# A fused attention and expert kernel on eight cores: weight loads cut into 40 and paced, filler products regrouped, and a new order on every engine

## What was changed

There are three parts.

The weights are loaded piece by piece, 40 loads instead of 18, into 40 tiles. A load waits until the load four before it has landed, so at most four weight loads are on their way. The first seven loads keep their sizes, and the order of the DMAs on SP stays as it was.

`filler` now makes one product for each call. There were 12 in 6 calls; now there are 9, each of which is a call of its own. The six that stood before the first `qk` (four before the first transposition, two behind it) are gone, three stand between `att_transposed(0)` and `projection(0)`, and the others are spread between `values(0)` and `up(0, 0)`.

The orders of ACT, POOL, DVE and PE are rewritten. No computation is added or dropped beside the fillers.

```diff
-LOAD_AT = [col for col in PIECE_AT if col < AT_ROUTED] + list(range(AT_ROUTED, WCOLS, SLICE)) + [WCOLS]
-LOADS = len(LOAD_AT) - 1
+AHEAD = 4
...
-        load_in = sems("load_in", LOADS)
+        load_in = sems("load_in", AHEAD)
...
             def load(k):
-                sp.dma_start(loaded[k][:], weights[:, LOAD_AT[k]:LOAD_AT[k + 1]]).then_inc(load_in[k], 16)
+
+                if k >= AHEAD:
+                    sp.wait_ge(load_in[k % AHEAD], 16 * (k // AHEAD))
+                sp.dma_start(loaded[k][:], weights[:, piece_cols(k)]).then_inc(load_in[k % AHEAD], 16)
...
-            for k in range(3, LOADS):
+            for k in range(3, PIECES):
                 load(k)
...
                 for k in pieces:
-                    act.wait_ge(load_in[load_of(k)], 16)
-                    copy(w_hi[:, piece_cols(k)], unsplit(k), ACT.Copy).then_inc(piece_hi, 1)
+                    act.wait_ge(load_in[k % AHEAD], 16 * (k // AHEAD + 1))
+                    copy(w_hi[:, piece_cols(k)], loaded[k][:], ACT.Copy).then_inc(piece_hi, 1)
...
-            def filler(count):
-
-                for n in range(count):
-                    mm(hb[2 * (n % 2)][:, D:], ident[:], ident[:, None, :].broadcast_to([P, 2, P]), start=True, stop=True)
+            def filler(n):
+
+                mm(hb[2 * (n % 2)][:, D:], ident[:], ident[:, None, :].broadcast_to([P, 2, P]), start=True, stop=True)
...
             pe.wait_ge(consts, 3)
-            filler(4)
             n1_transposed(0)
-            filler(2)
             qk(0, 0)
```

More of the change, by code:

```diff
@@ L174, in piece_cols @@
             return slice(PIECE_AT[k], PIECE_AT[k + 1])
-        def load_of(k):
-            return sum(at <= PIECE_AT[k] for at in LOAD_AT) - 1
-        def unsplit(k):
-            load = load_of(k)
-            return loaded[load][:, PIECE_AT[k] - LOAD_AT[load]:PIECE_AT[k + 1] - LOAD_AT[load]]
         def wait_split(eng, until):
@@ L856, in _ @@
             routing(0, 13)
-            gated(0)
+            v_transposed(2)
             divided(1, 2)
@@ L865, in _ @@
             moments(1, 1)
+            score_transposed(2, 0)
             variance(1, 1)
-            v_transposed(2)
+            shift(2, 1)
             normalised(1, 1)
+            g_rest(0)
             n2_lo(1)
             qk_transposed(3, 0)
-            score_transposed(2, 0)
+            score_transposed(2, 1)
             gated(1)
-            shift(2, 1)
             routing(1, 0)
@@ L900, in _ @@
             gated(5)
+            att_lo(2)
             g_rest(5)
-            v_transposed(3)
+            maximum(3)
             gated(6)
-            att_lo(2)
+            shift(3, 0)
             g_rest(6)
+            gated(7)
             residual(2)
-            maximum(3)
-            shift(3, 0)
-            gated(7)
             g_rest(7)
             gated(8)
+            v_transposed(3)
+            g_rest(8)
+            score_transposed(3, 0)
             statistics(1, 2)
+            shift(3, 1)
             moments(1, 2)
-            g_rest(8)
             variance(1, 2)
-            score_transposed(3, 0)
             gated(9)
+            score_transposed(3, 1)
             g_rest(9)
+            normalised(1, 2)
             gated(10)
-            shift(3, 1)
-            normalised(1, 2)
             g_rest(10)
-            score_transposed(3, 1)
+            n2_lo(2)
             gated(11)
             g_rest(11)
-            n2_lo(2)
             gated(12)
@@ L1209, in _ @@
             pe.wait_ge(consts, 3)
-            filler(4)
             n1_transposed(0)
-            filler(2)
             qk(0, 0)
             qk(0, 1)
-            filler(1)
-            n1_transposed(1)
-            values(0)
-            dots(0)
-            filler(3)
-            n1_transposed(2)
-            v_grouped(0)
+            values(0)
+            filler(0)
+            dots(0)
+            n1_transposed(1)
+            v_grouped(0)
+            filler(1)
+            filler(0)
             qk(1, 0)
             bias_spread()
+            n1_transposed(2)
+            filler(1)
             qk(1, 1)
@@ L1226, in _ @@
             attended(0, 0)
+            n1_transposed(3)
             attended(0, 1)
-            n1_transposed(3)
+            filler(0)
             dots(1)
             att_transposed(0)
+            filler(1)
+            filler(0)
+            filler(1)
+            projection(0)
             v_grouped(1)
-            projection(0)
-            filler(1)
-            filler(1)
             qk(2, 0)
+            qk(2, 1)
             n2_transposed(0)
-            values(2)
-            qk(2, 1)
+            filler(0)
             up(0, 0)
             attended(1, 0)
-            up(0, 1)
             attended(1, 1)
+            values(2)
             dots(2)
             comb_spread(0)
-            g_transposed(0)
+            up(0, 1)
             att_transposed(1)
+            v_grouped(2)
             projection(1)
             qk(3, 0)
-            down(0)
-            v_grouped(2)
+            g_transposed(0)
+            values(3)
             n2_transposed(1)
-            values(3)
+            qk(3, 1)
             up(1, 0)
             up(1, 1)
+            down(0)
+            g_transposed(1)
             up(2, 0)
-            g_transposed(1)
+            up(2, 1)
+            up(3, 0)
+            comb_spread(1)
             attended(2, 0)
-            qk(3, 1)
             down(1)
+            up(3, 1)
             attended(2, 1)
-            up(2, 1)
-            comb_spread(1)
-            up(3, 0)
-            up(3, 1)
-            att_transposed(2)
             down(2)
@@ L1297, in _ @@
             up(13, 0)
+            v_grouped(3)
+            down(11)
             attended(3, 0)
             attended(3, 1)
-            down(11)
+            comb_spread(2)
             up(13, 1)
-            comb_spread(2)
             att_transposed(3)
             projection(3)
+            down(12)
             g_transposed(13)
-            down(12)
             n2_transposed(3)
@@ L1312, in _ @@
             up(15, 0)
+            down(14)
             up(15, 1)
-            down(14)
             comb_spread(3)
```

215 lines of the change are left out of this document (107 added, 108 removed).

## The computation

```
def _L0_attn_ref(x, W_qkv, W_out, b_out):
    qkv = (x @ W_qkv).reshape(b, s, 3, NUM_HEADS, HEAD_DIM)
    q, k, v = (qkv[:, :, 0], qkv[:, :, 1], qkv[:, :, 2])
    scores = jnp.einsum('bshd,bsHd->bshH', q, k) / jnp.sqrt(jnp.float32(HEAD_DIM))
    w = jax.nn.softmax(scores, axis=-1)
    attn = jnp.einsum('bshH,bsHd->bshd', w, v).reshape(b, s, EMBED_DIM)
    return attn @ W_out + b_out
...
def _L0_ffn_ref(x, gate_w, W1, W2, W3, Ws1, Ws2, Ws3):
    weights, indices = _gate(xt, gate_w)      # sigmoid, best 2 of 4 groups, best 4 of 16 experts
    combine = jnp.einsum('tk,tke->te', weights, jax.nn.one_hot(indices, E, dtype=weights.dtype))
    h1 = jnp.einsum('td,eid->tei', xt, W1)
    h3 = jnp.einsum('td,eid->tei', xt, W3)
    g = jax.nn.silu(h1) * h3 * combine[:, :, None]
    y = jnp.einsum('tei,edi->td', g, W2)
    z = jax.nn.silu(xt @ Ws1.T) * (xt @ Ws3.T) @ Ws2.T
    return (y + z).reshape(shape)
...
x = x + _L0_attn_ref(_layernorm(x), W_qkv, W_out, b_out)
x = x + _L0_ffn_ref(_layernorm(x), gate_w, W1, W2, W3, Ws1, Ws2, Ws3)
```

## Where the time went without the edit

| | us |
|---|---|
| median of 3 runs | 176.39 (175.71 to 176.65) |
| the profiled execution, its own time | 176.81 |
| its span on the slowest core (core 3) | 174.7 |
| spans of the other cores | 169.9 to 173.7 |
| busy on core 3: PE, DVE, POOL, ACT | 158.4, 95.5, 86.8, 80.1 |

### Its profile

The page is one execution under the profiler, slowest core; times in us unless marked ns, Lnnn a source line. Parts: engine busy times, 40 slices in busy tenths (PEclk is TensorE's granted clock), DMA queues, the critical chain, the costliest instruction groups (busy, mean ns, idle before and its releaser), DMA issues.

```text
span 174.7 us, 3718 instructions; the slowest of 8 cores (169.9 to 174.7 us)
## 1 busy us (share of the span) xinstructions
PE 158.4 (91%) x1450; PEld 147.4 (84%) x1450; DVE 95.5 (55%) x236; ACT 80.1 (46%) x154; POOL 86.8 (50%) x84
## 2 busy tenths in 40 slices
PE   6869947997799999999999999689989999999983
PEld 5458736785789999999999998479989999999972
DVE  6588872898778573363653457554534333333332
ACT  3362953587179735844257359225522223231230
POOL 5172071399696288899968965010053222222220
PEclk9996996599699999999999999979999999999999
DMA  6899999990000000000000000000000001000001
GB/s 104 235 306 302 342 327 322 325 330 22 0 0 4 0 0 4 2 0 4 0 6 0 0 4 0 0 0 0 4 0 2 4 0 60 4 0 0 0 4 60
DMA packets 3731, 12.12 MB, mean 69 GB/s; under 512 B 385, under 2 KB 1410, under 8 KB 3714
## 3 DMA queue, kind: packets, MB, share of 16 engines
q1 hardware_dynamic: 3714, 11.88, 21.7%
HBM read 11.36 MB, written 0.52 MB: 68 GB/s over the span
## 4 chain that ended last, share of the span: by engine, by line
PE 72%; DVE 7%; ACT 7%; issue 5%; DMA 3%; POOL 3%; SPq 1%; DVEq 0%; POOLq 0%; ACTq 0%
PE hb L1152 32%; PE scores L1194 9%; PE y L1194 9%; PE hb L1005 4%; DMA xs<-x 3%; PE pa L1005 3%; PE scores L1005 3%; PE scores L1077 3%; PE ops L1099 2%; PE hb L1052 2%; POOL g L497 1%; PE pa L1110 1%; ACT g_hi L326 1%; PE scores L1178 1%; ACT work L275 1%
## 5 line engine op out<-in xcount | busy, mean ns | idle before, releaser
L1152 PE MATMUL hb<-xt,w_hi 128*128 128x256 f32 x352 | 56.6, 283 | 0.0
L497 POOL TENSOR_TENSOR g<-g,spread 128x512 f32<-128x512 f32 x22 | 28.4, 1290 | 49.7 <-ACT g L316 34.6
L479 POOL TENSOR_TENSOR w_lo<-loaded,w_hi 128x512 fp32r<-128x512 f32 (+3 forms) x38 | 49.6, 1327 | 1.8 <-ACT w_hi L236 1.7
L1152 PEld LDWEIGHTS hb<-xt,w_hi 128*128 128x128 f32 x352 | 48.1, 189 | 0.1
L1152 PE MATMUL hb<-xt,w_lo 128*128 128x256 f32 x176 | 35.2, 281 | 0.0
L775 DVE TENSOR_TENSOR g_lo<-hb,g_hi 128x512 fp32r<-128x512 f32 (+1 forms) x26 | 17.4, 670 | 29.6 <-ACT g_hi L326 29.5
L316 ACT ACTIVATE g<-hb 128x512 f32<-128x512 f32 (+1 forms) x26 | 15.0, 577 | 30.7 <-PE hb L1152 26.8
L769 DVE TENSOR_TENSOR hb<-hb,g 128x512 f32<-128x512 f32 x22 | 15.4, 699 | 24.7 <-POOL g L497 18.9
L326 ACT ACTIVATE g_hi<-hb 128x512 fp32r<-128x512 f32 (+1 forms) x26 | 15.1, 580 | 27.0 <-DVE hb L769 15.5
L1152 PEld LDWEIGHTS hb<-xt,w_lo 128*128 128x128 f32 x176 | 27.1, 189 | 0.0
L236 ACT ACTIVATE w_hi<-loaded 128x512 fp32r<-128x512 f32 (+3 forms) x40 | 24.4, 638 | 3.5 <-DMA loaded<-weights 3.4
(11 more groups left out here) (123 smaller groups left out, 259.2 us busy)
## 6 DMA issues: line engine op xcount, KB each, us to landing
loaded<-weights SPq DMA_DIRECT2D x11, 768.0 KB, 19.7
loaded<-weights SPq DMA_DIRECT2D x4, 256.0 KB, 5.7
loaded<-weights SPq DMA_DIRECT2D x1, 384.0 KB, 8.7
loaded<-weights SPq DMA_DIRECT2D x1, 368.0 KB, 7.4
loaded<-weights SPq DMA_DIRECT2D x1, 352.0 KB, 7.9
xs<-x SPq DMA_DIRECT2D x2, 128.0 KB, 4.3
xs<-x SPq DMA_DIRECT2D x1, 256.0 KB, 6.3
out<-xs SPq DMA_DIRECT2D x1, 256.0 KB, 2.2
```

Source lines behind the costliest of these rows:

```text
L479: tt(w_lo[:, piece_cols(k)], unsplit(k), w_hi[:, piece_cols(k)].bitcast(F32), ALU.subtract).then_inc(piece_lo_p, 1)
L497: tt(g[:], g[:], spread[UNITS[k][1]][:].rearrange("p q t -> p (q t)"), ALU.mult).then_inc(scaled_done, 1)
L1152: last = mm(bank[:, q * PT:(q + 1) * PT], w[:, first:first + P], xt[p][:, part, k2, :], start=w is w_hi and part == 0 and k2 == 0, stop=w ...
```

## Forecast, written ahead of the run

Bound: the attention chain until about 50 us, with PE's instruction wait, then PE's own work. 4.2 - 0.4 + 0.5 = 4.3 us, less 0.5: 3.8; from 176.81 to 173.0, less 0.4: 172.6 us (171.0 to 174.0).

## Measured

Run time went down by 2.9%.

| | before | after |
|---|---|---|
| median of 4 runs each, same chip | 176.44 us (175.71 to 176.65) | 171.32 us (170.58 to 171.82) |
| ratio | | 0.9713, 95% interval 0.9668 to 0.9759 |
| the profiled execution, its own time | 176.81 us | 170.58 us |
| spans of the eight cores | 169.9 to 174.7 us | 167.0 to 168.3 us |

The change makes the kernel 2.9% faster: 5.1 us, where 3.8 were forecast. The time lies inside the range, and on its early side. The profiled execution of the changed kernel is the fastest of its four, and that of the kernel before is 0.4 us over its median, so the two profiles differ by 6.2 us and the medians by 5.1. In the other three executions of the changed kernel one or two cores have a mean clock of 0.988 to 0.990, as cores with one stretch of 3.4 us at 1.2 GHz have in the profiles here, and one of these cores ends last each time, at 169.0 to 169.6 us.

A forecast was written before the change was run, and what follows sets the result against it.

The forecast's parts named there:

- rival 2: Wait in dots(1) stays, its block late for another reason than queue length; only order gains: 175.9 us, chance 0.08.
- The wait goes, all of it: PE's wait of 3.10 us in dots(1) on core 3 disappears completely with paced loads.
- PE still runs dry: Sign of failure: PE again out of instructions; expected was no "issue" idle time over 0.5 us inside dots(1).
- there by 19: PE's instruction block, asked for just ahead of 14.76 us, takes 3 to 5 us; needed at about 23.
- Loads at cost 0: Paced 256 KB weight loads cost 0, hidden behind ACT's order; DMA done at 41 to 48 us.
- The opening: Without opening fillers, qk and values run at low clock, 2.8 us for 1.2; dots(0) starts at the same time.
- The chain: Tiles 0 and 1, att_transposed(0) to n2_transposed(1): the latter at 45.5 in place of 49.71 us, 4.2 gained.
- DVE's order as a cost: Tile 0: v_transposed(1), 1.04 us, ahead of the division and maximum(1), 1.22 us, ahead of att_lo(0) delay the chain.
- Tile 3: up(13, 1) fills the 0.68 us in which PE waited for the division: 0.5 us gained.
- The low stretches: Allowance of 0.5 us off the gain, as new idle time ahead of n2_transposed(1) can cost a core a low-clock stretch.
- Rival 4: More is gained: all cores near core 1's level, with one low stretch or none: 169.6 us, chance 0.12.
- Rivals 1 and 3: Low clock lasting into dots(1), 174.6 us, chance 0.15; low clock through tiles 0 and 1's attention chain, 177.6 us, 0.08.

The follow-up runs named there:

- held: Kernel before, with the ten loads of routed slices from the second on held back until the second softmax_exp of tile 0: 175.89 us, ratio 1.0020.
- few_fillers: Changed kernel with seven of its nine single fillers taken out, the one ahead of dots(0) and the first behind it kept: 172.51 us, ratio 0.9753.
- warm_again: Changed kernel with the six opening fillers of the kernel before put back, measured a second time: 169.82 us, ratio 0.9679.
- order_only: Changed kernel with the loads of the kernel before: 18 loads, slices of 768 KB, all queued at once: 173.13 us, ratio 0.9839.

## Review

### Why the prediction was right, and where it missed

**The bound and the cause: right.** The wait in `dots(1)` was PE without instructions, and the packet stood behind the weights: it comes ahead of PE's 214th product in every order, with the queue empty it is gone on all cores, and with more queued the worst of it grows. The Trainium skill, Runtime: NRT & Kernel Launch, section Instruction fetch mechanics, says blocks of 16 KiB are fetched while the one before runs, and that crossing into the next is mostly hidden. The packets of 0.02 MB agree. On hiding, this case differs in the kernel before, with the DMA engines at 97% with data (2.55 to 3.35 us on eight cores), and agrees in `held`, where they are idle (none). So rival 2 is excluded as a cause, though paced loads on their own left a good part of the wait, and most of the gain is not the wait's: the orders alone make 1.6 of the 2.9%, with the wait still on five cores.

**The wait goes, all of it: missed, by 1.04 us on the core that counts.** "PE still runs dry" was one of the signs of failure that I had named, and on core 4 it does. The step that failed is "there by 19", from a request at 14 us: the packets start at 19.2 to 22.7 us, and as PE goes on some 2.4 us behind a packet's start and is at its 214th product at about 24, one has to start by about 21.6. That is so on seven cores (the latest at 21.4) and not on the eighth. The rate was also not the 327 GB/s that I divided by.

**Loads at cost 0: right in price, not in figures.** The end is 50 to 53 us, where I said 41 to 48. ACT waits for no piece from the fourth on, as forecast, and PE never waits for a split behind 50 us. The Trainium skill, DMA: Bandwidth & Descriptors, section Rules for kernel authors, asks for 1 MiB or more in a DMA for the most bandwidth. The runs agree to a small part at most: with eight loads of 256 KB on their way a core moves 299 to 303 GB/s, with all the long ones queued 331 to 337. With four of 256 KB it is 213 to 237, so most of the loss is the window's and not the size's. Nobody waited for that bandwidth, and with the small ones the kernel is faster.

**The opening: mechanism as forecast, price missed.** The opening ran at 1.2 GHz and the level was back during `dots(0)`, which began at 12.76 as forecast (12.93 before), `attended(0, 1)` ended at 22.1 (22.4 forecast). But "the same time as before" was the wrong comparison: by the medians of the cores `dots(0)` is at 12.5 us in the kernel before, at 12.7 in the changed one, and at 11.7 with the fillers back in the new order. So the new order brings it forward (by piece 2, I take it), and the missing fillers ate that. The 2.8 us "in place of 1.2" do not follow from the rows either: six products took 1.66 and 0.71 us, which makes 5.0 and 2.1 for 18. By the starts above a product takes 0.21 and 0.12, so 1.7 more for 18, of which the waits hide a part.

**The chain: right, by rows.** On the slowest core, with the forecast in brackets: `att_transposed(0)` 25.38 (25.4), `projection(0)` 27.12 (27.1), `n2_transposed(0)` 31.33 (31.45), end of `up(0, 0)` 33.64 (33.7), `comb_spread(0)` 37.76 (38.2), `n2_transposed(1)` 44.69 (45.5). The first agrees by luck: on this core it waited for the rest of `dots(1)`, while the division had ended at 24.71. On core 3 it is at 24.24, and there DVE is what it waits for. The last two were sooner since no part of this stretch is at the low clock any more: from `comb_spread(0)` to `n2_transposed(1)` it is 6.93 us, for which I had left 7.3 of the 7.6.

**DVE's order as a cost: missed.** I booked `v_transposed(1)` ahead of the division as 1.04 us lost against what could be gained, and the maximum as 1.22 us on `att_lo(0)`. Undoing both makes the chain longer by 0.8 us on core 1. The values were those of the rows; what I left out is that the work that moves ahead no longer stands behind, on an engine that is full.

**Tile 3: missed.** 0.5 us forecast, 0.0 measured. I looked at what fills the wait, not at what the moved `comb_spread(2)` waits for itself.

**The low stretches: missed, and the largest term.** I took 0.5 us off, for a new low stretch on the worst core, and left the two at 44.40 and 112.70 where they were. In the profiled execution there is no new one, and the two are gone on every core. That is some 0.9 us behind `n2_transposed(1)` and most of the 0.8 by which that came sooner than forecast. In the other three executions the worst core did have one, which is what the allowance stood for. From slowest core to slowest core the terms are: 5.0 us up to `n2_transposed(1)` for 4.2, and 1.4 behind it for 0.1; less the 0.2 by which the time around the spans is longer, that is the 6.2 us of the profiled executions, 2.4 more than the 3.8. The medians take 1.1 of that back. So the 3.8 came near the 5.1 in part by luck. Rival 4 described what happened (all cores near the level of the best), with too much gain. Rivals 1 and 3 did not come in the profiled execution: no core was low behind `dots(0)`. But `few_fillers` shows that their mechanism is real, and what stood against it were the fillers in the middle, which I had costed only as time.

**What stays open.** Which part of the orders removes the low stretches at 42 and 110 us: it is the orders, not the pacing, and at 110 it is neither the exchange in tile 3 nor the seven fillers; more was not tried. And when PE asks for a block: in `held` the packets start at 18.4 to 20.0 us with nothing queued, while in `warm_again` five of eight start at 13.8 to 15.2 with four loads on their way, and the other three at 19.0 to 19.8, in one and the same program. With all loads queued the packets start at 21.7 to 24.9 us in the kernel before and at 17.3 to 23.2 in `order_only`. The queue is one part of the delay; the rest these runs don't show.

### What to carry to other kernels

An idle time on PE with "issue" as its releaser, at the same product on all cores while the DMA engines are full, points at the instruction stream. Two tests are cheap: count PE's products up to it in versions with different orders, and hold some loads back. Here four small loads on their way cured most of it without starving anyone, and two did not feed ACT. Removing such a wait alone can give nothing, since the next one (here weights that come late, and the clock) takes its place. When the time is that of the slowest of eight cores, look at what separates the cores first: here low stretches of the clock. Fillers in PE's own idle times kept most of them away at next to no cost, not all, and no run tells beforehand on which core one falls. And when a step is moved ahead on an engine, book what it no longer delays, and what it will wait for itself in the new place.

### What the runs showed of the hardware

An instruction packet is one transfer of 0.02 MB, and PE went on 2.2 to 2.5 us after it started on the eight cores before (packet at 24.9 and product at 27.18 on core 3; 22.7 and 25.11 on core 4 after). This much of a wait is not time in the queue. Where PE stood for two packets in a row (core 2 of `few_fillers`), 122 products lay between the two places. The clock's level also differed from core to core for one program on one chip: with one order of work, one core had no low stretch and ended at 166.7 us, and another had four and ended at 172.9. Loads of 256 KB moved 213 to 237 GB/s for a core with four on their way, 192 to 198 with three and 299 to 303 with eight, on the cores read (0, 3, 4 and 6, behind 13.3 us).
